# Cross attention: the sum of the exponentials over all keys by eight accumulating matmuls per step

## The edit

GpSimd's addition and its tile are left out. TensorE sums both halves itself: eight matmuls with the ones instead of four, where those of the second half accumulate onto those of the first. They need the exponentials alone, which TensorE has already waited for. Besides, one semaphore of ScalarE's normalization is merged with another, with the same waits.

```diff
--- before.py
+++ after.py
@@ -819,7 +819,6 @@
         o_hi = sb("o_hi", [P, 2, CH, S], F32R)
         o_lo = sb("o_lo", [P, 2, CH, S], F32R)
         e = sb("xe", [P, 2, HEADS_IN, 2 * S])
-        e_sum = sb("e_sum", [P, HEADS_IN, S])
         o32 = sb("o32", [P, 2, S])
         inv = sb("xinv", [P, S])
         ones = sb("ones", [P, H])
@@ -861,7 +860,6 @@
         s_mm = sem("s_mm")
         clipped = sem("clipped")
         e_ready = sem("xe_ready")
-        e_summed = sem("e_summed")
         av_mm = sem("av_mm")
         inverted = sem("inverted")
         normed = sem("normed")
@@ -878,7 +876,6 @@
         x1_kept = sem("x1_kept")
         mask_ready = sem("mask_ready")
         scaled = sem("scaled")
-        less_ready = sem("less_ready")
         x1_shifted = sem("x1_shifted")
         z_shifted = sem("z_shifted")
         z_done = sem("z_done")
@@ -1022,10 +1019,11 @@
                         pe.matmul(psA[h * H:(h + 1) * H, 0:S], v[:, par, kt, c * P + h * H:c * P + (h + 1) * H],
                                   e[:, c % 2, h, kt * S:(kt + 1) * S], start=kt == 0, stop=kt == 1,
                                   tile_position=(0, h * H))
-                pe.wait_ge(e_summed, b * CH + c + 1)
-                for h in range(HEADS_IN):
-                    last = pe.matmul(psA[h * H:(h + 1) * H, S:2 * S], ones[:], e_sum[:, h, :], start=True, stop=True,
-                                     tile_position=(0, h * H))
+                for kt in range(HALVES):
+                    for h in range(HEADS_IN):
+                        last = pe.matmul(psA[h * H:(h + 1) * H, S:2 * S], ones[:],
+                                         e[:, c % 2, h, kt * S:(kt + 1) * S], start=kt == 0, stop=kt == 1,
+                                         tile_position=(0, h * H))
                 last.then_inc(av_mm, 1)
 
             def output(b, par, j):
@@ -1258,12 +1256,12 @@
 
             def x1_norm(b):
                 act.wait_ge(rooted[0], b + 1)
-                nc.scalar.activation(less[:, 0, :], rstd[:, 0, :], ACT.Identity, scale=-1.0).then_inc(less_ready, 1)
-                act.wait_ge(less_ready, b + 1)
+                nc.scalar.activation(less[:, 0, :], rstd[:, 0, :], ACT.Identity, scale=-1.0).then_inc(x1_shifted, 1)
+                act.wait_ge(x1_shifted, b * 3 + 1)
                 for j in range(2):
                     nc.scalar.activation(shift[:, 0, j:j + 1], mv[:, 0, j, 0:1], ACT.Identity, scale=less[:, 0, j:j + 1]
                                          ).then_inc(x1_shifted, 1)
-                act.wait_ge(x1_shifted, b * 2 + 2)
+                act.wait_ge(x1_shifted, b * 3 + 3)
                 wait(act, x1_kept, b * 2)
                 for j in range(2):
                     nc.scalar.activation(x1[:, j, :], acc[:, tile_at(b, j), :], ACT.Identity, scale=rstd[:, 0, j:j + 1],
@@ -1351,12 +1349,6 @@
                 nc.gpsimd.tensor_tensor(o_lo[:, par, c, :], o32[:, c % 2, :], o_hi[:, par, c, :].bitcast(F32),
                                         ALU.subtract).then_inc(o_ready, 1)
 
-            def sum_e(b, c):
-                pool.wait_ge(e_ready, (b * CH + c + 1) * HALVES)
-                wait(pool, av_mm, b * CH + c)
-                nc.gpsimd.tensor_tensor(e_sum[:], e[:, c % 2, :, 0:S], e[:, c % 2, :, S:2 * S], ALU.add
-                                        ).then_inc(e_summed, 1)
-
             def add_bias(b):
                 for j in range(2):
                     tile = acc[:, tile_at(b, j), :]
@@ -1401,8 +1393,6 @@
                             split_c(b + 2)
                     if i == 1 and live(b + 1):
                         root(0, b + 1, (x1_ready, (b + 1) * 2))
-                    if live(b):
-                        sum_e(b, i)
                     pb, pc = before(b, i)
                     if live(pb):
                         split_o(pb, par if i else 1 - par, pc)
```

## What the kernel has to compute

```python
# cross attention, 16 heads of 32
scores = jnp.clip(jnp.einsum('bhsd,bhtd->bhst', q, k) / scale, -50.0, 50.0)
scores = jnp.clip(jnp.where(attend, scores, -10000.0), -50.0, 50.0)
probs = jax.nn.softmax(scores, axis=-1)
probs = probs / (probs.sum(axis=-1, keepdims=True) + 1e-08)
ctx = jnp.einsum('bhst,bhtd->bhsd', probs, v)
```

## Baseline

| what | us |
|---|---|
| time, median of 3 runs | 1523.41 (1523.33 to 1525.0) |
| the profiled execution's own time | 1524.37 |
| its span | 1522.5 |
| TensorE busy | 1388.2 (91%) |
| VectorE busy | 1231.4 (81%) |
| ScalarE busy | 801.8 (53%) |
| GpSimd busy | 741.3 (49%) |
| GpSimd's addition into `e_sum`, 32 times | 76.1, one 2.377 |

### One profiled run, no edit

One profiled execution on the slowest core, in us unless ns is written; L12 is line 12 of the kernel. 1 busy time (PEld: TensorE's weight loads), 2 busy tenths in 40 slices (PEclk: granted clock), 3 DMA queues, 4 the chain that ended last, 5 costly groups with the idle time before them and its releaser, 6 DMA issues.

```text
span 1522.5 us, 24965 instructions
## 1 busy us (share of the span) xinstructions
PE 1388.2 (91%) x8338; PEld 1090.1 (72%) x8338; DVE 1231.4 (81%) x1990; ACT 801.8 (53%) x1798; POOL 741.3 (49%) x781
## 2 busy tenths in 40 slices
PE   5899999999999999999999999889999997459986
PEld 4788888888888888888888888767777775213332
DVE  6988888888888888888887888647788888669996
ACT  4444444545445444455555455445655555248884
POOL 4434335235334334333443433354677775547984
PEclk9999999999999999999999999989999999679998
DMA  5401101011011010021112011230000004014433
GB/s 209 164 3 42 56 15 42 28 42 42 28 42 41 29 42 15 15 70 56 36 45 101 14 62 35 76 112 15 15 15 14 14 1 173 0 26 96 88 86 94
DMA packets 73380, 79.92 MB, mean 52 GB/s; under 512 B 46006, under 2 KB 46518, under 8 KB 72892
## 3 DMA queue, kind: packets, MB, share of 16 engines
q1 hardware_dynamic: 73276, 78.73, 17.0%
HBM read 59.83 MB, written 8.40 MB: 45 GB/s over the span
## 4 chain that ended last, share of the span: by engine, by line
PE 45%; DVE 32%; issue 11%; POOL 7%; ACT 3%; DMA 1%; DVEq 1%; SPq 0%; POOLq 0%; ACTq 0%
PE psum L326 9%; PE psum L328 8%; PE psum L327 8%; DVE rope_b L513 6%; PE psum L942 3%; PE psum L367 3%; DVE p L522 3%; DVE total_e L526 3%; DVE acc L556 2%; PE psum L943 2%; PE psum L944 2%; DVE s L494 2%; PE psum L388 2%; DVE rope_a L513 2%; DVE xinv L1095 2%
## 5 line engine op out<-in xcount | busy, mean ns | idle before, releaser
L730 POOL TENSOR_TENSOR qk<-rope_a,rope_b 128x512 f32<-128x512 f32 x128 | 177.2, 1384 | 569.2 <-DVE rope_b L513 569.2
L326 PE MATMUL psum<-x_hi,w_hi 128*128 128x512 f32 x512 | 210.3, 411 | 11.2 <-POOL w_lo L724 11.2
L328 PE MATMUL psum<-x_hi,w_lo 128*128 128x512 f32 x512 | 201.6, 394 | 0.0
L327 PE MATMUL psum<-x_lo,w_hi 128*128 128x512 f32 x512 | 200.7, 392 | 0.0
L513 DVE SCALAR_TENSOR_TENSOR rope_b<-psum,qk_bias,sin 64x512 f32<-64x512 f32 x256 | 192.0, 750 | 3.7
L604 ACT ACTIVATE e<-s 128x384 f32<-128x384 f32 x128 | 66.3, 518 | 243.1 <-DVE s L494 243.1
L494 DVE SCALAR_TENSOR_TENSOR s<-psum,tri 128x384 f32<-128x384 f32 x128 | 70.7, 552 | 121.5 <-PE psum L367 121.5
L326 PE MATMUL psum<-w_hi,x_hi 128*128 128x256 f32 x512 | 147.4, 288 | 0.0
L327 PE MATMUL psum<-w_lo,x_hi 128*128 128x256 f32 x512 | 144.7, 283 | 0.0
L328 PE MATMUL psum<-w_hi,x_lo 128*128 128x256 f32 x512 | 144.6, 282 | 0.0
L618 ACT ACTIVATE e<-p 128x128 f32<-128x128 f32 x128 | 39.3, 307 | 184.5 <-DVE p L522 184.5
(11 more groups left out here) (184 smaller groups left out, 3883.7 us busy)
## 6 DMA issues: line engine op xcount, KB each, us to landing
stage<-w_self_dram SPq DMA_DIRECT2D x64, 256.0 KB, 2.9
w_raw<-w_ffn_dram SPq DMA_DIRECT2D x32, 512.0 KB, 3.7
acc<-xT_dram SPq DMA_DIRECT2D x4, 1024.0 KB, 7.7
acc<-x_dram SPq DMA_DIRECT2D x1, 4096.0 KB, 15.0
w_signs<-w_sign SPq DMA_DIRECT2D x16, 256.0 KB, 2.2
c_raw<-ctxT_dram SPq DMA_DIRECT2D x8, 512.0 KB, 3.6
xstage<-w_cross_dram SPq DMA_DIRECT2D x16, 256.0 KB, 3.0
w<-w_signs SPq DMA_DIRECT2D x2, 2048.0 KB, 11.8
```

Of the source, the lines that this page charges most:

```text
L326: pe.matmul(ps, ah, bh, start=n == 0, stop=False)
L327: pe.matmul(ps, ah, bl, start=False, stop=False)
L328: last = pe.matmul(ps, al, bh, start=False, stop=n == len(pairs) - 1)
L730: nc.gpsimd.tensor_tensor(qk[:, k % 2, which, :], rope_a[:, which, :], rope_b[:, which, :], ALU.add).then_inc(qk_ready, 1)
```

## Timing with the edit

Run time stayed within half a per cent, down by 0.43%.

| | before | after |
|---|---|---|
| time, median (5 runs each) | 1525.0 us | 1518.53 us |
| ratio, 95% interval | | 0.9957 [0.9946, 0.9968] |
| profiled execution's span | 1522.5 us | 1517.1 us |
| GpSimd busy | 741.3 us | 668.4 us |
| TensorE busy | 1388.2 us | 1397.2 us |

The kernel is 6.5 us faster. Where in the cross attention that comes from is read by the distance between the first score matmuls of one element and those of the next, from the timelines of TensorE; "drain" is the distance from the first scores of element 7 to the first matmul of the feed-forward block.

What follows compares the result with a forecast made beforehand. The prediction took the cross attention's chain between TensorE and VectorE as the bound, with TensorE saturated in a steady element's last 14.10 us. It summed 1523.4 - 0.5 (seven elements) - 4 (drain) to about 1519 us, range 1512 to 1527.

Steps and rivals of the forecast that it cites:

- The seven elements: Cross attention before the drain: each element ends about where it was; together between -3 and +3 us, likeliest -0.5.
- The added matmuls: Four more per step, 1.7 us of TensorE work per element; one group counts, +0.45 us, 1.3 us disappears in idle.
- The addition's indirect cost: Steady elements: GpSimd's 2.35 us per step draws out VectorE's small work beside it; removal gives 0.5 to 1 us per element.
- a long pair of normalizations: VectorE's pair held the chain for 3.05 us where others held it for under 1 us.
- The cap: Steady elements: TensorE has only 0.75 us of idle left to take up the gain from VectorE's work.
- The drain: End of cross attention: GpSimd's sum 2.35 us in the chain, TensorE waits 6.9, against 1.7 of matmuls; 4 us off.
- The other side: Cross attention: no added matmul hides, 13.8 us over 8 elements, less 4 at the end: 1533 us; slower by over 0.2%: 0.14.

## Afterwards

### Why the prediction was right, and which of its terms were not

The measured cause: the kernel is 6.5 us faster (1525.0 to 1518.53 us, ratio 0.9957 [0.9946, 0.9968]) because GpSimd's addition is gone from where the last of the eight batch elements drains. There the time from the last element's first scores to the feed-forward block fell from 71.45 to 64.97 us, by 6.48. Of that, 3.98 us is GpSimd's time: an addition of other data put back in its place, for which nobody waits, made the drain that much longer. The other 2.50 us is what tying the sum to TensorE cost beyond the matmuls that replace it. In the seven element periods before, what the added matmuls cost and what the missing addition gave back came out even (-0.2 us in sum).

- **The time, 1519.0 us predicted, 1518.53 measured.** Right in direction and in place: nothing much in the seven elements, the gain at the end. That the two times lie 0.5 us apart is luck in part. The forecast took 4.5 us off a median of 1523.4, and the change took 6.5 off one of 1525.0, which had moved up with two more runs of the kernel before.
- **The seven elements, -0.5 us predicted between -3 and +3; measured -0.2.** The sum was right, but I had every element end about where it was. The first two lost 0.82 and 1.32 us: TensorE sets their pace, and the added matmuls count. The three in the steady middle (elements 3 to 5) gained 0.70 each.
- **The added matmuls, 0.43 us a step, one step of four exposed in a steady element.** Right. With four matmuls and no addition (half of the keys left out of the sum) a steady element took 35.90 us against 36.42, 0.52 less, of which 0.45 lies in the second step. What I left out is that the first elements have less VectorE work to hide the others: before the change VectorE is busy 26.87 of 35.00 us of element 1, and 32.98 of 37.10 in a steady one. In element 1 three of the four steps paid 0.43 us each.
- **The addition's indirect cost, that it draws out VectorE's work beside it by 0.5 to 1 us per steady element.** Right in kind and too small: with GpSimd adding other data that nobody waits for, a steady element took 37.58 us instead of 36.42, so 1.16. The forecast set a long pair of normalizations against others that held the chain for under 1 us; those others were drawn out too, each normalization of a steady element 937 ns long before and 539 after. With the addition of other data in the fourth step alone the element took 37.57 us, with it in the first two steps alone 36.40. In the fourth step VectorE normalizes SBUF to SBUF, and that work is held up while GpSimd's instruction runs: 1204 ns apiece with the addition there alone, 542 with it elsewhere. The Trainium skill's page "SBUF — State Buffer", section "Who interferes with whom", says that VectorE's `tensor_scalar` can enter a mode that uses both of VectorE's port pairs, one of them shared with GpSimd, and that whoever comes second is blocked for the whole instruction; the pair that takes 3.27 us behind an addition begun 0.27 us earlier, and 1.00 us without it, agrees.
- **The cap, only 0.75 us of TensorE's idle left to take the gain up.** The mechanism was right: in the changed kernel TensorE is busy 36.34 of 36.45 us of a steady period, and its chain there is TensorE nearly throughout. The size was off: I charged 4 x 0.43 = 1.7 us of new TensorE time, and its busy time rose by 1.30 (35.04 to 36.34). So an element could shrink by 0.70 us, where I had put it near zero.
- **The drain, -4 us.** Right in its cause, and mis-sized: -6.48. I had priced it by the addition's 2.35 us in the chain and TensorE's 6.9 us of waiting for it, less 1.7 us of matmuls and some VectorE time. The runs divide it otherwise. TensorE's wait, the larger term of the forecast, is worth at most 2.50 us net (71.45 against 68.95), after 0.56 us for the added matmuls. Additions that nobody waits for made the drain 3.98 us longer (68.95 against 64.97): in the fourth steps alone 2.28, where the pair of normalizations takes over 3 us, and in the first two steps alone 1.34, where the addition stands before GpSimd's residual work in its order. That long pair I had counted in the steady elements only. Eight matmuls in the last two elements alone gave the drain of the whole change, 64.89 us; in the elements before alone they left it at 70.55 us, and the kernel no faster (ratio 1.0 [0.999, 1.0009]).
- **The other side, 1533 us.** It needed all added matmuls exposed. Of the 1.7 us per element, 0.86 and 1.32 were exposed in the first two and 0.5 in a steady one, and from the fourth element on the missing addition paid for them.

What stays open: of the 3.98 us that GpSimd's time costs in the drain, 0.36 are in neither of the two partial runs; the addition in the third step alone was not tried, and each partial kernel was run once. That it is the SBUF ports that hold VectorE up was argued from the timelines and the page; the runs show that the work beside the addition is longer, and where.

### What to carry to other kernels

An addition on an engine that is off the chain can cost a microsecond per round without anyone waiting for it, when it runs beside another engine's SBUF-to-SBUF work: leave the wait out and keep the work, as a run, before pricing the wait alone. Work added to an engine costs nothing in the steps where another one is later, and up to its full chain time in the others, so price it step by step. And look at the last round by itself: with little left to cover it, a side engine's work and its place in that engine's order count in full, and the drain gave 6.48 of the 6.68 us that the cross attention lost here.

### What the runs showed of the hardware

The feed-forward block, untouched, took 181.2 us in the kernel before and 184.5 in the one with four matmuls. TensorE's granted clock was lower in the latter, a mean of 0.86 against 0.67 in the block's third 15 us, with TensorE busy throughout in both; its 121st matmul record begins 41.05 us into the block in the one and 44.40 in the other, and the block ends with that lag. That is half of the gain studied here, so a stage is better compared by its own length than by the kernel's time. What made the clock differ is not shown.

Four matmuls in their own 32 columns each held the chain for 0.43 us together. Each leaves two records of 0.379 us in the profile of the kernel before, and the first records of the four begin within 0.02 us of each other (1208.06 to 1208.08 us), the second ones 0.216 us later. The Trainium skill's page "TensorEngine Tiling (Array Packing)", section "Key Properties", says that tiles work independently, and this agrees.
